# A convolution and mixture-of-experts block on one core: VectorE's order within a slot

### What is the reference?

```python
x = x + conv_ref(ln_c(x))                 # binarized 3x3 convolution
# conv_ref: batch norm, m = mean |xn| over channels, sign(xn) * sign(W) convolved,
#           times a 3x3 box mean of m, times alpha per channel, relu
t = to_tokens(x)                          # one token per pixel, 64 values
n = ln_t(t)
logits = n @ router_w.T                   # 8 experts
rw, re = top_k(softmax(logits), 2);  rw = rw / rw.sum(-1)
out = n
for e in range(8):
    h = gelu(n @ w1[e] + b1[e])
    out = out + combine[:, e:e+1] * (h @ w2[e] + b2[e])
x = from_tokens(t + out)
```

### What does the change do?

VectorE's slot is put in another order. It now begins with the steps of `route_weigh` and of `split_rstd`, taken in turn; then come the normalizing and the rest of `route_weigh`, two weightings, the result, the variance and all of `route_gap`, the gating, and the other two weightings. `split_rstd` is called at stage RPART in place of RSTD, so it works in each slot on the chunk whose Newton steps ran in the slot before. All operations stay the same. `second_half` calls `route_weigh`, `first_half` calls `route_gap`, `weighed` calls `weigh`.

```diff
                     def rstd_step(n):
-                        on(tau, j, RSTD, lambda p, k: split_rstd(p, k, n))
+                        on(tau, j, RPART, lambda p, k: split_rstd(p, k, n))
+
+                    second_half(1)
+                    rstd_step(1)
+                    second_half(2)
+                    rstd_step(2)
+                    second_half(3)
+                    rstd_step(3)
+                    second_half(4)
+                    rstd_step(4)
+                    second_half(5)
                     on(tau, j, NORM, normed)
-                    second_half(1, 2, 3, 4, 5, 6)
+                    second_half(6, 7, 8, 9, 10, 11)
                     weighed(0)
-                    second_half(7, 8)
                     weighed(1)
                     if boxed:
                         take_box(tau + BOX_AHEAD)
+                    on(tau, j, DONE, result)
                     on(tau, j, RSTD, take_variance)
-                    second_half(9)
+                    first_half(1)
                     on(tau, j, RSTD, halve)
+                    first_half(2)
+                    on(tau, j, RSTD, first_guess)
+                    first_half(3)
                     on(tau, j, MAG - 1, take_magnitude)
-                    second_half(10)
-                    on(tau, j, RSTD, first_guess)
-                    first_half(1)
-                    second_half(11)
-                    first_half(2)
-                    on(tau, j, DONE, result)
                     box_step(1)
-                    first_half(3)
+                    first_half(4)
                     box_step(2)
-                    first_half(4)
+                    first_half(5)
+                    box_step(3)
+                    first_half(6)
+                    box_step(4)
+                    first_half(7, 8)
                     on(tau, j, CONV, gate)
-                    box_step(3)
-                    first_half(5)
                     weighed(2)
-                    box_step(4)
-                    first_half(6)
-                    rstd_step(1)
                     weighed(3)
-                    first_half(7)
-                    rstd_step(2)
-                    first_half(8)
-                    rstd_step(3)
-                    rstd_step(4)
```

### Where does the old version spend its time?

The page is one execution under the profiler, slowest core; times in us unless marked ns, Lnnn a source line. Parts: engine busy times, 40 slices in busy tenths (PEclk is TensorE's granted clock), DMA queues, the critical chain, the costliest instruction groups (busy, mean ns, idle before and its releaser), DMA issues.

```text
span 1775.4 us, 41229 instructions
## 1 busy us (share of the span) xinstructions
PE 1561.9 (88%) x9461; PEld 584.7 (33%) x9461; DVE 1410.3 (79%) x4535; ACT 1037.0 (58%) x1663; POOL 671.8 (38%) x2180
## 2 busy tenths in 40 slices
PE   6999848699998898998988998998898989999897
PEld 2333313233333332333333333333333333333232
DVE  3888832688888888788878887888788888888884
ACT  4666636466666665565655665666566666555453
POOL 2444403534443434334334343343343434344310
PEclk8999958799999999999999999999999999999999
DMA  5888645589998998898879898898889899888777
GB/s 165 258 254 257 212 141 162 126 196 234 221 235 210 223 215 219 193 221 220 217 194 223 214 224 198 213 228 210 206 212 222 214 225 222 196 189 186 176 185 171
DMA packets 161164, 367.84 MB, mean 207 GB/s; under 512 B 29328, under 2 KB 132096, under 8 KB 160928
## 3 DMA queue, kind: packets, MB, share of 16 engines
q1 hardware_dynamic: 159904, 364.61, 81.8%
q10 hardware_dynamic: 1024, 0.61, 0.1%
HBM read 283.92 MB, written 54.59 MB: 191 GB/s over the span
## 4 chain that ended last, share of the span: by engine, by line
issue 26%; POOL 25%; DVE 25%; PE 15%; DMA 3%; POOLq 2%; SPq 2%; DVEq 1%; ACT 1%; ACTq 0%
DVE hs L1192 7%; POOL x1t L1398 6%; POOL rtz L1347 5%; POOL rtz L1346 5%; POOL rtz L1345 4%; POOL rt L1348 4%; PE bank L773 4%; PE z L759 4%; PE bank L686 2%; POOLq L1342 2%; DMA c_scratch<-stat 2%; DVE u L1182 2%; PE bank L532 1%; PE z L525 1%; POOL prt L1348 1%
## 5 line engine op out<-in xcount | busy, mean ns | idle before, releaser
L759 PE MATMUL z<-u,w1s 64*128 64x448 f32 x1792 | 436.4, 587 | 101.7 <-DVE hs L1192 101.0
L1192 DVE TENSOR_TENSOR hs<-z,cbc 128x896 f32<-128x896 f32 x448 | 486.9, 1088 | 28.4 <-DMA cbc<-c_scratch 10.9
L919 ACT ACTIVATE z<-z,b1s 128x896 f32<-128x896 f32 x448 | 420.7, 974 | 61.7 <-PE z L759 61.4
L773 PE MATMUL bank<-hs,w2s 128*64 128x448 f32 x1792 | 406.0, 554 | 0.0
L1384 POOL COPY cs<-cs 112x192 bf16<-112x192 bf16 x112 | 39.2, 350 | 717.9 <-DVE cs L1272 717.9
L759 PEld LDWEIGHTS z<-u,w1s 64*128 64x128 f32 x1792 | 147.7, 189 | 331.2 <-DVE hs L1192 222.1
L899 ACT ACTIVATE stat<-bank 128x448 f32<-128x448 f32 x109 | 59.3, 544 | 189.6 <-PE bank L525 189.6
L773 PEld LDWEIGHTS bank<-hs,w2s 128*64 128x64 f32 x1792 | 107.7, 136 | 157.8 <-issue 130.9
L686 PE MATMUL bank<-xs,cw_pass 128*64 128x448 bf16 x1344 | 151.6, 361 | 0.0
L1392 POOL TENSOR_TENSOR x1t<-yr,xin 128x448 f32<-128x448 f32 x112 | 126.7, 1131 | 48.4 <-POOL rt L1348 35.3
L1137 DVE CAST cs<-rt 112x8 bf16<-112x8 f32 x112 | 21.9, 196 | 140.1 <-POOLq L1349 140.1
(11 more groups left out here) (147 smaller groups left out, 2753.3 us busy)
## 6 DMA issues: line engine op xcount, KB each, us to landing
cbc<-c_scratch SPq DMA_DIRECT2D x448, 448.0 KB, 7.3
xin<-in_x_dram SPq DMA_DIRECT2D x168, 224.0 KB, 7.9
xs<-sg SPq DMA_DIRECT2D x448, 58.0 KB, 4.0
v_scratch<-x1t SPq DMA_DIRECT2D x112, 224.0 KB, 2.8
vt<-v_scratch SPq DMA_DIRECT2D x112, 224.0 KB, 8.0
out_dram<-ob SPq DMA_DIRECT2D x112, 224.0 KB, 5.9
xs<-in_x_dram SPq DMA_DIRECT2D x56, 224.0 KB, 3.3
c_scratch<-stat SPq DMA_DIRECT2D x112, 28.0 KB, 8.4
```

The costliest lines, as they stand in the source:

```text
L759: pe.matmul(bank[2 * (m % 2) + i][:, :CH], w1s[rows, m * 128:(m + 1) * 128], u[rows, k, :], start=True, stop=True).then_inc(z_ps, 1)
L773: mm = pe.matmul(rows[i], w2s[:, m, :], hs[:, m, i, :], start=False, stop=(m == EP - 1))
L919: nc.scalar.activation(hidden, hidden, ACT.Gelu, bias=b1s[:, m:m + 1]).then_inc(h_done, 1)
L1192: nc.vector.tensor_tensor(hs[:, m, :, :], z[:, 2 * (m % 2):2 * (m % 2) + 2, 0:CH], cbc[:, b, m, :, :], ALU.mult).then_inc(s_done, 1)
```

### How fast was the old version?

| what | before |
|---|---|
| median of 3 runs | 1777.69 us (1776.04 to 1778.87) |
| the profiled execution | 1777.2 us |
| its span | 1775.4 us |
| TensorE busy | 1561.9 us (88%) |
| VectorE busy | 1410.3 us (79%) |
| ScalarE busy | 1037.0 us (58%) |
| GpSimd busy | 671.8 us (38%) |
| DMA, share of 16 engines (main queue) | 81.8% |

### What was expected?

The prediction took TensorE's own slot as the bound, 12.9 minus 0.9 to 1.2 us: 97 to 130 us saved over some 108 slots, cut to 90 us for late cbc rows and box slots, giving 1688 us, range 1650 to 1735.

### Faster or slower?

Change in run time: -4.8%.

| what | before | after |
|---|---|---|
| median | 1776.87 us (4 runs, 1775.77 to 1778.87) | 1691.49 us (4 runs, 1688.67 to 1697.26) |
| ratio to before | | 0.9522, 95% interval 0.9492 to 0.9553 |
| span of the profiled execution | 1775.4 us | 1695.5 us |

What follows compares the result with a forecast made beforehand.

Steps and rivals of the forecast that it cites:

- The main cause: VectorE's wait for GpSimd's Newton steps at the first split, 116.1 us in 100 waits, would leave the path.
- The second relief: VectorE's key operation, 1.07 us beside GpSimd's addition against about 0.22 us for neighbours; some 0.8 us of its slot may go.
- Routing ahead of the weightings: About 3.2 us of VectorE work before the first weighting; TensorE has some 5 us of other work, so no wait there.
- The sum: TensorE's slot falls from 12.9 to 11.7 to 12.0 us, 97 to 130 us in all; 90 us remain after transfers.
- The way to the other side: Dependent routing steps delay two weightings, layer 1's second half waits 0.3 us more per slot: 1810 us; slower 0.06.
- the share of busy DMA engines: DMA engines, busy 0.87 to 0.92 before, would be at 0.95 with slots of 11.8 us, taking back part of the gain.

### Why was the prediction right, and where a step of it missed?

The forecast was 1688 us (1650 to 1735); the kernel took 1691.49 us, from 1776.87 us.

- **The main cause.** I said that VectorE's wait for GpSimd's Newton steps, 116.1 us in 100 slots, stood behind TensorE's wait for the last weighting. That holds. Moving only the split of the reciprocal deviation to the next slot, with all other operations of VectorE in their old order, gave 1687.16 us, the whole gain. The wait was a link of a loop: first guess on VectorE, 5.54 us until GpSimd's Newton steps are done and the split starts, 7.36 us of VectorE's work until the next guess, 12.90 us in all, one slot. Once the split takes the value of the slot before, the Newton steps run beside VectorE's work and no longer in line with it. TensorE's wait for the weighted hidden layer fell from 89.9 to 10.8 us. That wait alone is no measure of the gain: with GpSimd's Newton steps put ahead of its addition it fell from 81.1 to 27.3 us between 400 and 1600 us, and the kernel still took 1769.56 us, as the loop through the two engines was hardly shorter.
- **The second relief.** I expected VectorE's slot to lose some 0.8 us because the operation that makes the routing keys would no longer run beside GpSimd's addition. It did fall, from 0.96 to 0.23 us. Two things were wrong with the step. Another routing step now met GpSimd's other addition and grew from 0.22 to 0.73 us, so that 0.2 us were left. And that time did not matter: the kernel with only the split moved kept the long operation at 0.95 us and was no slower, and moving the normalizing to the front took 0.5 us a slot out of the other one and left the time at 1694.22 us.
- **Routing ahead of the weightings costs nothing.** I said that routing, splits and normalizing take VectorE about 3.2 us, and that TensorE has some 5 us of other work before it needs the first weighting. The end was right: its waits for weighted values are 10.8 us in all, and the one in the slot shown, 0.30 us, came behind combine rows that arrived late. The margin was thinner than I said. In that slot VectorE took 4.1 us (928.67 to 932.78 us), as one routing step was 0.7 us longer, and TensorE had 4.2 us of other work.
- **What the order did by itself.** The prediction gave the new order no part in removing the wait. With the split in its old slot the new order alone took 1713.31 us, 63.7 us less than before, since GpSimd's copy and addition were out of the way and the Newton steps began 0.24 us behind the first guess in place of 1.99 us. The two parts don't add up: 89.8 and 63.7 us alone, 85.4 us together, as both take away the same wait.
- **The sum.** I put TensorE's own slot at 11.7 to 12.0 us, worth 97 to 130 us over 108 slots, and took 7 to 40 us back for transfers: late combine rows and the slots with box work. With two of the second pass's loads cut to an eighth, the new order took 1658.28 us, 118.7 us less than before, with a slot of 11.65 us; with full loads it gives 33.2 us of that back. Both terms were of the right size. The slot of the changed kernel, transfers included, is 12.0 us between 400 and 1600 us, 0.87 us less than before.
- **What the transfers cost, and how.** I had spoken of the share of busy DMA engines only: 0.95 expected at 11.8 us, and 0.93 measured at 12.0 us. The runs show something more. SyncE's queue puts the combine rows to DRAM, 28 KB a slot, and reads them back. In the changed kernel it waits 391.9 us for that put to land (8.7 us each) before it issues the reads, in place of 94.1 us before. Putting each put ahead of the reads cost 28.6 us with the same bytes. How the 33 us divide between load and order stays open.
- **The way to the other side**, 0.3 us more of TensorE's waiting in each slot behind the routing, did not come about: the slot became 0.87 us shorter.

### What carries over to other kernels?

In a software pipeline over several engines, look for a wait that comes back in every slot, and walk from it to its own next occurrence. If each link starts as soon as the one before ends, and none of them has time to spare, it is a loop; taking the value a slot later opens it without any operation becoming cheaper. Here that gave 5.0%. Shortening a link helps by what the whole loop loses, as one engine's freed time can come back as another's: the new order of VectorE made the loop 1.1 us shorter and gave 3.6%; the Newton steps put ahead of the addition took 1.25 us out of one link, put 0.93 us into the other and gave 0.4%. Once a loop is open, ask which limit is next: here it was the transfers, and exchanging put and reads in their queue made the changed kernel 28.6 us slower.

### What did the runs show of the hardware?

**A small VectorE operation is held up by a GpSimd addition.** In the slots shown, operations of 112 x 64 or 112 x 8 elements with their inputs in SBUF took 0.95 to 1.12 us when GpSimd's addition of 1.13 us had started just before, and ended 0.02 to 0.1 us after it; otherwise they took 0.16 to 0.25 us. The operation that is held up changes with the order: L1224 in the kernel before (957 ns on average), L1248 in the changed one (730 ns), L1141 or L1143 with the Newton steps first (1.11 and 1.12 us). The weightings, which read one input from PSUM and one from SBUF, took 1.08 to 1.09 us on average in all kernels, beside an addition or not. In the Trainium skill, "SBUF — State Buffer", section "Who interferes with whom", VectorE instructions with two SBUF inputs contend with GpSimd instructions that read SBUF; those with at most one do not, outside the modes that use two ports, which casts can enter, and in those modes whoever issues first gets the shared ports for the whole instruction. These traces agree: 957 ns beside the addition for two SBUF inputs, 1.09 us either way for the weighting. The cast L1143, with one SBUF input, was held up too; no row shows in which mode it ran.

**A put of 28 KB can take 8.7 us to land.** Issued just behind four reads of 448 KB each, it landed in 8.7 us; issued when those reads had landed, in 2.7 us (medians). The Trainium skill, "DMA: Bandwidth & Descriptors", section "Queues, rings and completion order", says that a transfer's semaphore increment lands only after every earlier write of that DMA engine. The two landing times agree with it, though no run here kept the put apart from the rest of the load.
